# Seven products over pairs of query tiles for an attention output projection, with probabilities normalised ahead of their transposes

### What does this kernel compute?

```python
xn  = (x - mean(x)) / sqrt(var(x) + 1e-5)
q, k, v = split(xn @ w_qkv.T, 3)                 # 2048 x 512 each
attn = softmax(where(causal, (q @ k.T) * scale, -big))
s = (attn @ v) @ w_out.T + b_out                 # the output projection: 2048x512 by 512x1024
h = silu(xn @ (w_gate/127).T) * (xn @ (w_up/127).T)   # hidden 3072
g = silu(h @ (w_down/127).T)
out = x + s * g
```

### What was edited?

- The projection of two query tiles (a pair; 256 rows by 512 by 1024) becomes seven products of 128x256 by 256x512 halves, each 2 x 3 matmuls of 512 columns, where two tiles took 4 x 12 such matmuls. The left operands are the four blocks of the attention output and four sums of them (VectorE; the sums are over 256 columns), rounded to a high half (ScalarE) and a low one (VectorE). The right operands are blocks of the projection weights and their differences, prepared at the end of the first stage and the start of attention.
- Products 1, 2 and 6 of a pair stand in the iteration of the next even tile, 5, 7, 3 and 4 in that of the next odd one; for the last pair they follow the last value product, with the first product of the feed-forward part between 1 and 2.
- A pair's result is put together by one ScalarE copy and eight VectorE operations of 512 columns; it had been four.
- ScalarE multiplies each probability row by 1/rowsum, in place, before it is transposed; VectorE no longer does so after the projection. TensorE's transposes of tile i wait for that.
- Transposed blocks all go to one bank: each group of four waits until the group before has been split. The value product goes group by group, with the transposes of group g+2 behind the values of group g.
- Buffers are placed anew. Half of the feed-forward part's transposed input (xs) is now loaded only after the transposes of tile 14, where all was loaded before attention. The preparation of one weight unit moves from tile 1 to tile 3, of the next from 3 to 4.

```diff
-SP = 16.0
-SG = 1.0 / 16.0
+SP = 8192.0
+SG = 16.0 / (SA * SP)
...
+KP = 1.0 / (16.0 * SD)
+PSTEPS = [1, 2, 6, 5, 7, 3, 4]
+WSTEPS = [5, 6, 7, 1, 2, 3, 4]
...
+    def p_bank(p, pr):
+        last = p == NP - 1
+        if pr in (1, 2):
+            return 4 if last else 7
+        if pr in (5, 3):
+            return 7
+        return 6 if last else 5
...
-        for pr in range(2):
-            gp.dma_start(out=xs[:, pr], in_=xs_d.ap()[pr]).then_inc(on["dXS"], 16)
+        gp.dma_start(out=xs[:, 1], in_=xs_d.ap()[1]).then_inc(on["dXS"], 16)
         for u in range(8, NATT):
             prep_load(u)
-        gp.wait_ge(on["av_mm"], NT)
+        gp.wait_ge(on["tr_mm"], groups_to(NT - 2))
+        gp.dma_start(out=xs[:, 0], in_=xs_d.ap()[0]).then_inc(on["dXS"], 16)
+        gp.wait_ge(*p_done(NP - 1, 4))
+        gp.wait_ge(on["x4q"], NP - 2 + NP)
         gp.wait_ge(on["dS0"], 16 * NP)
+        gp.wait_ge(on["dS1"], 16 * NP)
...
         def turn(i, g):
-            te.wait_ge(on["sm_exp"], i + 1)
-            before = turn_before(i, g)
-            if before is None and g:
-                te.wait_ge(on["x4q"], NP - 2)
-            elif before is None:
+            te.wait_ge(on["sm_nrm"], i + 1)
+            if i == 0:
                 te.wait_ge(on["v_lo"], 2 * NP)
             else:
-                te.wait_ge(on["p_lo"], before)
+                te.wait_ge(on["p_lo"], turn_no[i, g])
             pf = pf_first[i] if i < 2 else pfull[i % 2]
             for j in range(4 * g, min(4 * g + 4, i + 1)):
-                ins = te.transpose(bank(4 + g % 2)[:, (j - 4 * g) * 128:(j - 4 * g + 1) * 128], pf[:, j * 128:(j + 1) * 128], ident)
+                ins = te.transpose(bank(4)[:, (j - 4 * g) * 128:(j - 4 * g + 1) * 128], pf[:, j * 128:(j + 1) * 128], ident)
             ins.then_inc(on["tr_mm"], 1)
 
-        def values(i):
-            if i:
-                te.wait_ge(on["oa_lo"], i)
-            else:
+        def values(i, g):
+            if g == 0 and i:
+                te.wait_ge(on["oa_f"], i)
+            elif g == 0:
                 te.wait_ge(on["qk_lo"], 4 * NP - 3)
-            for j in range(i + 1):
-                if j % 4 == 0:
-                    te.wait_ge(on["p_lo"], turn_no[i, j // 4] + 1)
+            te.wait_ge(on["p_lo"], turn_no[i, g] + 1)
+            for j in range(4 * g, min(4 * g + 4, i + 1)):
                 for m in range(KQ):
                     o = bank(6)[:, m * 128:(m + 1) * 128]
                     ds = slice(m * 128, (m + 1) * 128)
-                    for q, (va, pa) in enumerate(three([vtk[0][:, j, ds], vtk[1][:, j, ds]], [pT[i % 2][0][:, j], pT[i % 2][1][:, j]])):
+                    for q, (va, pa) in enumerate(three([vtk[0][:, j, ds], vtk[1][:, j, ds]], [t[:, j] for t in pT_of(i)])):
                         ins = mm(o, va, pa, j == 0 and m == 0 and q == 0, j == i and q == 2, shared=True)
-            ins.then_inc(on["av_mm"], 1)
-
-        def project(i, n2):
-            cols = slice(n2 * 512, (n2 + 1) * 512)
-            te.wait_ge(on["oa_lo"], i + 1)
-            if i == 0 and n2 == 0:
-                te.wait_ge(on["wo_lo"], KQ)
-                te.wait_ge(on["x3q"], NP - 2)
-            elif i + 1 < NT:
-                te.wait_ge(on["pj_st"], 2 * i + n2)
+            if g == blocks(i) - 1:
+                ins.then_inc(on["av_mm"], 1)
+
+        def project(p, pr):
+            last = p == NP - 1
+            if pr == 1:
+                te.wait_ge(on["oe_lo"], p + 1)
+                if p == 0:
+                    te.wait_ge(on["x3q"], NP - 2)
+                elif last:
+                    te.wait_ge(on["p_lo"], len(turn_order))
+                else:
+                    te.wait_ge(on["x3q"], NP - 2 + p)
+            elif pr == 2:
+                te.wait_ge(on["s1q"], NP - 2 + p + 1)
+            elif pr == 6:
+                te.wait_ge(on["sum_lo"], NP + p + 1)
+                if p == 0:
+                    te.wait_ge(on["x4q"], NP - 2)
+                elif last:
+                    te.wait_ge(on["oa_f"], NT)
+                else:
+                    te.wait_ge(on["x4q"], NP - 2 + p)
+            elif pr == 5:
+                if last:
+                    te.wait_ge(on["x3q"], NP - 2 + p)
+                else:
+                    te.wait_ge(on["c11p"], p + 1)
+            elif pr == 7:
+                te.wait_ge(on["u2q"], NP - 2 + p + 1)
+            elif pr == 3:
+                te.wait_ge(on["s15q"], NP - 2 + p + 1)
             else:
-                te.wait_ge(on["p_lo"], len(turn_order))
-            oa = oaT[i % 2]
-            for kc in range(KQ):
-                for q, (a, w) in enumerate(three([oa[0][:, kc], oa[1][:, kc]], [wo[0][:, kc, cols], wo[1][:, kc, cols]])):
-                    ins = mm(bank(pj_bank(i, n2)), a, w, kc == 0 and q == 0, kc == KQ - 1 and q == 2)
-            ins.then_inc(on["pj_mm"], 1)
+                te.wait_ge(on["x7q"], NP - 2 + p + 1)
+            if p == 0:
+                te.wait_ge(on["wq_lo"], 8 + WSTEPS.index(pr) + 1)
+            for kc in range(2):
+                acts = [oaop[:, hl, LEFT[pr], kc * 128:(kc + 1) * 128] for hl in range(2)]
+                for q, (a, w) in enumerate(three(acts, [t[:, kc] for t in wo[pr]])):
+                    ins = mm(bank(p_bank(p, pr)), a, w, pr in (1, 6, 5) and kc == 0 and q == 0, kc == 1 and q == 2, shared=True)
+            ins.then_inc(on["pr_mm"], 1)
...
+        values(0, 0)
+        for i in range(1, NT):
+            p = i // 2 - 1
+            turn(i, 0)
+            if i + 1 < NT:
                 scores(i + 1)
-            if i:
-                for g in range(min(2, blocks(i))):
-                    turn(i, g)
-                project(i - 1, 0)
-                for g in range(2, blocks(i)):
-                    turn(i, g)
-            values(i)
-            if i:
-                project(i - 1, 1)
-        project(NT - 1, 0)
-        project(NT - 1, 1)
+            if blocks(i) > 1:
+                turn(i, 1)
+            if p >= 0:
+                for pr in ((5, 7) if i % 2 else (1,)):
+                    project(p, pr)
+            for g in range(blocks(i)):
+                values(i, g)
+                if g + 2 < blocks(i):
+                    turn(i, g + 2)
+            if p >= 0:
+                for pr in ((3, 4) if i % 2 else (2, 6)):
+                    project(p, pr)
+        project(NP - 1, 1)
+        product(0, 0, 0)
+        for pr in PSTEPS[1:]:
+            project(NP - 1, pr)
...
+        def wo_sum(n):
+            if n == 1:
+                ve.wait_ge(on[f"dB{B11}"], 32)
+                ve.wait_ge(on[f"dB{B12}"], 32)
+                ve.wait_ge(*qk_done(NP - 2, 4))
+                ve.wait_ge(*q_kept(NP - 2))
+                ve.tensor_tensor(wot, wof[B12], wof[B11], ALU.subtract).then_inc(on["wt_sum"], 1)
+            elif n == 2:
+                ve.wait_ge(on[f"dB{B22}"], 32)
+                ve.wait_ge(on["wq_lo"], 8 + 1)
+                ve.tensor_tensor(wot, wof[B22], wot, ALU.subtract).then_inc(on["wt_sum"], 1)
+            elif n == 3:
+                ve.tensor_tensor(wof[B12], wof[B22], wof[B12], ALU.subtract).then_inc(on["wt_sum"], 1)
+            else:
+                ve.wait_ge(on[f"dB{B21}"], 32)
+                ve.wait_ge(on["wq_lo"], 8 + 2)
+                ve.tensor_tensor(wot, wof[B21], wot, ALU.subtract).then_inc(on["wt_sum"], 1)
+
+        def wo_split(n):
+            pr = WSTEPS[n]
+            ve.wait_ge(on["wq_hi"], 8 + n + 1)
+            ve.scalar_tensor_tensor(wo[pr][1], wo_src(pr), SD, wo[pr][0], ALU.mult, ALU.subtract).then_inc(on["wq_lo"], 1)
...
+        def inv_row(i):
+            ve.wait_ge(on["sm_exp"], i + 1)
             if i >= 2:
-                ve.wait_ge(on[f"dS{i % 2}"], 16 * (i // 2))
-            elif i == 1:
-                ve.wait_ge(on["dQs0"], 16 * NP)
-                ve.wait_ge(on["dQs1"], 16 * NP)
-            ve.scalar_tensor_tensor(stl[i % 2][:, cols], bank(pj_bank(i, n2)), invr[i % 2], b_bc[:, cols],
-                                    ALU.mult, ALU.add).then_inc(on["pj_st"], 1)
-
-        def wo_split(kc):
-            ve.wait_ge(on["wo_hi"], kc + 1)
-            ve.scalar_tensor_tensor(wo[1][:, kc], wof[kc], SD, wo[0][:, kc], ALU.mult, ALU.subtract).then_inc(on["wo_lo"], 1)
-
+                ve.wait_ge(on["sm_nrm"], i - 1)
+            ve.reciprocal(invr[i % 2], rsum[i % 2]).then_inc(on["inv_r"], 1)
+
+        def even_lo(p):
+            ve.wait_ge(on["oe_hi"], p + 1)
+            ve.tensor_tensor(oaop[:, 1, 0:2], oaf[:, 0:2], oaop[:, 0, 0:2], ALU.subtract).then_inc(on["oe_lo"], 1)
+
+        def odd_sums(p):
+            a11, a12, a21_, a22, t1, t2, t3, t4 = (oaf[:, k] for k in range(8))
+            ve.wait_ge(on["oa_f"], 2 * p + 2)
+            if p:
+                ve.wait_ge(on["sum_lo"], NP + p)
+            own.mark(ve.tensor_tensor(t1, a21_, a22, ALU.add))
+            ve.tensor_tensor(t3, a11, a21_, ALU.subtract)
+            ve.wait_ge(own.sem, own.n)
```

(320 more changed lines are left out.)

94 lines of the change are left out of this document (43 added, 51 removed), and 2 rows, old and new, of the table EARLY_SUMS.

### What did one profiled run look like?

The page is one execution under the profiler, slowest core; times in us unless marked ns, Lnnn a source line. Parts: engine busy times, 40 slices in busy tenths (PEclk is TensorE's granted clock), DMA queues, the critical chain, the costliest instruction groups (busy, mean ns, idle before and its releaser), DMA issues.

```text
span 1438.5 us, 31390 instructions; the slowest of 8 cores (1434.6 to 1438.5 us)
## 1 busy us (share of the span) xinstructions
PE 1413.9 (98%) x12652; PEld 1055.9 (73%) x12652; DVE 757.4 (53%) x1075; ACT 355.8 (25%) x472; POOL 70.8 (5%) x134
## 2 busy tenths in 40 slices
PE   5999999999999999999999999999999999999997
PEld 3887887766676778888646888746888745888743
DVE  6887664554444332756413666514665613575613
ACT  5553432311121111322201222201232301232201
POOL 0000000000000000100002000002000002000002
PEclk9999999999999999999999999999999999999999
DMA  9459864798766356955779555679555679655543
GB/s 272 155 126 287 248 174 137 169 284 218 221 168 170 95 173 193 267 153 155 209 221 295 155 154 153 197 214 306 164 155 153 183 223 293 182 155 152 148 131 117
DMA packets 82319, 274.28 MB, mean 191 GB/s; under 512 B 9345, under 2 KB 9601, under 8 KB 78466
## 3 DMA queue, kind: packets, MB, share of 16 engines
q1 hardware_dynamic: 65810, 195.46, 44.7%
q0 software_dynamic: 14496, 73.41, 19.5%
q10 hardware_dynamic: 1872, 3.41, 0.9%
HBM read 222.43 MB, written 68.68 MB: 202 GB/s over the span
## 4 chain that ended last, share of the span: by engine, by line
PE 95%; DVE 2%; issue 1%; ACT 1%; DMA 0%; DVEq 0%; POOLq 0%; ACTq 0%
PE ps L520 93%; PE ps L645 1%; PE ps L528 1%; ACT xt L1325 0%; DMA xt<-x 0%; DVE wql L870 0%; DVE xr L921 0%; DVE st L877 0%; DVE st L878 0%; ACT wqh L1308 0%; ACT qst L1307 0%; DVE qst L937 0%; ACT xr L1307 0%; DVE wvl L866 0%; DVE vspan L1021 0%
## 5 line engine op out<-in xcount | busy, mean ns | idle before, releaser
L520 PE MATMUL ps<-xs,ring 128*128 128x256 f16 x5376 | 587.5, 273 | 0.0
L520 PEld LDWEIGHTS ps<-xs,ring 128*128 128x128 f16 x5376 | 526.0, 98 | 61.7
L520 PE MATMUL ps<-ring,hA_hi 128*128 128x512 f16 x672 | 254.7, 379 | 0.0
L520 PE MATMUL ps<-ring,hA_lo 128*128 128x512 f16 x672 | 254.7, 379 | 0.0
L520 PE MATMUL ps<-xr,wqh 128*128 128x128 f16 x1728 | 147.0, 219 | 1.5 <-DVE q_s L956 1.5
L520 PE MATMUL ps<-xr,wql 128*128 128x128 f16 x864 | 145.8, 219 | 0.0
L520 PEld LDWEIGHTS ps<-xr,wqh 128*128 128x128 f16 x1728 | 133.5, 98 | 4.5 <-issue 1.6
L520 PEld LDWEIGHTS ps<-ring,hA_lo 128*128 128x128 f16 x672 | 65.8, 98 | 78.9
L520 PEld LDWEIGHTS ps<-ring,hA_hi 128*128 128x128 f16 x672 | 65.8, 98 | 78.8
L1307 ACT ACTIVATE hA_hi<-fh 128x1536 f16<-128x1536 f32 (+1 forms) x48 | 81.3, 1693 | 50.4 <-DVE fh L1181 50.4
L520 PE MATMUL ps<-pT_hi,v_hi 128*128 128x128 f16 x544 | 92.0, 219 | 0.8 <-issue 0.8
(11 more groups left out here) (165 smaller groups left out, 1535.2 us busy)
## 6 DMA issues: line engine op xcount, KB each, us to landing
ring<-wst_scr SPq DMA_DIRECT2D x252, 512.0 KB, 3.8
xs_scr<-xr POOLq DMA_DIRECT2D x8, 1792.0 KB, 8.1
xs<-xs_scr POOLq DMA_DIRECT2D x8, 1792.0 KB, 18.0
pb<-wprep POOLq DMA_DIRECT2D x13, 1024.0 KB, 10.6
wst_scr<-tb SPq DMA_DIRECT2D x52, 256.0 KB, 4.2
wst_scr<-pb SPq DMA_DIRECT2D x39, 256.0 KB, 3.6
xt<-x SPq DMA_DIRECT2D x16, 512.0 KB, 8.4
sscr<-stl SPq DMA_DIRECT2D x16, 512.0 KB, 4.5
```

The costliest lines, as they stand in the source:

```text
L520: return te.matmul(out, lhsT, rhs, start=start, stop=stop, skip_group_check=shared)
```

### How fast was the old version?

| | before |
|---|---|
| median of 3 runs | 1439.53 us (1439.13 to 1500.01) |
| the profiled execution: time, span | 1440.29 us, 1438.5 us |
| spans of the 8 cores | 1434.6 to 1438.5 us |
| TensorE busy, share of span | 98% |
| VectorE, ScalarE, GpSimd busy | 53%, 25%, 5% |
| chain of waits that ended last | 95% TensorE |

### What was expected?

The prediction took attention to be bound by TensorE: 10.4 us of matmuls removed and 5 us of stalls given back make -5.4 us, so 1434 us, with a range of 1427 to 1442 us.

### Did it help?

The kernel now needs 0.79% more time.

The changed kernel takes 1450.13 us (median of 6 runs) where the kernel before takes 1439.10 us in the same comparison: a ratio of 1.0079, 95% interval 1.0067 to 1.009, about 11 us slower. The profiled execution took 1451.62 us, with a span of 1450.1 us on core 1, the slowest; the spans of its cores reach from 1441.7 to 1450.1 us, where those of the kernel before lay within 4 us.

The account below looks back on a forecast made before the run.

Parts of the forecast that it names:

- about 5 us of new stalls: Attention: time given back by new TensorE waits in the first tiles and at the end, estimated at 5 us in sum.
- The step that failed: Attention: ScalarE and VectorE have room for added sums, splits and a ScalarE pass per row, off the path setting the end.
- The 10.4 us that were removed: Projection: each of 8 pairs gets 42 matmuls instead of 48, at 0.216 us each, so 10.4 us go.
- Stalls in the first tiles: Tile 2's scores to transposes: about 2.5 us of stall; elsewhere in first tiles, with seven weight operands split, about 1 us.
- The end of attention: Last odd tile: copy, sums and two roundings, 5 to 6 us, against some 4.3 us of products: 1 to 2 us stall.
- The late half of xs: Load sharing DMA engines with first ring loads lands after TensorE wants it; a 15 us stall would make 1449 us.

### Why was the prediction wrong?

It said 1434 us, 5 us faster: 10.4 us of projection matmuls less, about 5 us of new stalls. Measured was 1450.1 against 1439.1 us, outside its range of 1427 to 1442. With a second set of result buffers the time would be 1441.7 us (the ratio below times 1439.1), so about half of the 16 us between forecast and result is the wait for a store, for which the forecast had no term; the other half is mostly stalls that it had sized too small, the clock, and a rest that stays open.

- **Main cause of the outcome: the wait for the result store, which the prediction did not have.** The change collects a pair of query tiles in one pair of result buffers. The next pair's product 1 comes as early as the start of the tile in which the store of the pair before is issued, and ScalarE's copy of it, the first write into the buffer, must wait for that store to land. On the slowest core ScalarE waited 24.9 us for stores in five places, up to 9.1 us at a time, with the exponential of the next tile behind it in program order and TensorE's product 2 waiting for it. TensorE waited 8.3 us for this copy and 2.4 us for work queued behind it, of 19.3 us in all. With a second set of buffers and nothing else moved but the waits that guard them, the kernel took 1.0018 times the time before (1.0005 to 1.0031) where the change took 1.0079 (1.0067 to 1.009): about three quarters of the loss. In mean spans of cores at full clock it is 7.3 us of 8.9, or 6.6 of 8.1 if the kernel before is taken on the changed kernel's chip.
- **The step that failed** is the sentence that ScalarE and VectorE have the room for the added work, which put its cost at nothing. By busy time they do (ScalarE 14.1 of 50 us, VectorE 27.7 of 50 in the stretch with the longest wait), but an engine that works in order and waits for a DMA is not free, whatever its busy share. The prediction looked at durations and at data chains and at no buffer's reuse, though the diff has the copy of product 1 wait for `dS1`, the semaphore of the store.
- **The 10.4 us that were removed: right.** 48 matmuls are gone, and twelve of the remaining ones still take 2.59 us in a full stream (293.63 to 296.22 us, core 1), 0.216 us each. With second result buffers and without the normalisation and four operand splits the kernel was 4.0 us faster on average per core than before; 10.4 us less the 6.0 us by which its waits exceed those before is 4.4.
- **Stalls in the first tiles: right mechanism, too small.** Forecast were 2.5 us for the short chain from tile 2's scores to its transposes and 1 us elsewhere; the trace of core 1 shows 2.25 and 1.67 us within that chain (waits for tile 1's low half and for tile 2's normalised rows) and 1.46 and 1.12 us at tile 0 and at tile 2's values, 6.5 in all against 3.5. The normalised rows, with what depends on them, cost about 3 us (mean span 1441.8 against 1444.8 us without and with them). The splitting of four weight operands, one of which stands ahead of tile 1's low half on VectorE, cost 1.4 to 2.0 us.
- **The end of attention: right size, wrong reason.** Forecast were 1 to 2 us for the sums and roundings of the last tile; TensorE waited 2.34 us, but for the copy behind the store of the pair before. With the second buffers no wait was left there. That the size came out near was luck.
- **One bank for the transposes** was not priced at all. It is hidden wherever scores stand between the first two groups; tile 15 has no next tile whose scores could stand there, and TensorE waited 1.9 us (and 0.6 us once in tile 14). No run gave the second bank back, so what it is worth was not tested.
- **The late half of xs**, named as the strongest way to the other side, did not happen: no wait of TensorE for it appears on any core. TensorE waited for DMA at second hand elsewhere, through the copy behind the result stores.
- **The clock, without a term in the forecast.** After the wait of 4.45 us the granted clock fell: it was 0.55 from 354 to 357 us, and matmuls of 512 columns came 0.43 us apart instead of 0.22, which is the lower of the two levels (1.2 instead of 2.4 GHz). By the rows below (0.91 over 4 us and 0.55 over 3) this one stall cost another 1.7 us. After the wait of 2.34 us at the end the clock was 0.72 from 557 to 563 us, again 1.7 us.

```profile
350.00:354.00 4.00, 1.27 (x5) 0.59 (x6) 1.31 (x3) 1.69 (x3) 0.53 (x1) 0.91 0.69 131
354.00:357.00 3.00, 3.00 (x9) 1.05 (x8) 2.90 (x6) 2.10 (x3) 0.00 (x0) 0.55 0.91 159
357.00:362.00 5.00, 5.00 (x27) 2.49 (x26) 2.13 (x4) 0.76 (x2) 0.00 (x0) 1.00 0.94 204
```

These rows are stretches of the changed kernel on core 1: us, busy us by engine (TensorE first), granted clock, DMA share and GB/s.

The sum for core 1, whose span grew by 12.0 us (1438.1 to 1450.1): 10.4 us less of matmuls, 18.2 us more of waits from 262 to 600 us (19.3 against 1.1) but 1.3 us less before (14.2 against 15.5), and 3.4 us of lower clock, together 9.9. The last 2.1 us are not accounted for. Waits are counted against modelled ends of matmuls, which may hide a little of each; this was not tested.

### What carries over to other kernels?

When a change makes one buffer hold more and be stored less often, look at how soon after the store's issue the next write stands, not at how often it is stored: here the stores landed about as fast as before (median 6.1 against 5.5 us), only the distance to the next write had shrunk. Look at what stands behind that write on its engine; a copy that waits for a DMA holds the softmax of the next tile with it. And before reordering a full DMA queue in favour of one wait, ask which other load moves back: with the result stores put ahead of the weight stores they landed sooner (median 3.4 against 5.4 us on one core), but TensorE then waited for rows held up by a late weight load, and of the 7.3 us that a second set of buffers gave, this gave 1.4 at most.

### What did the runs show of the hardware?

- A stall of 4.45 us of TensorE had a price beyond itself: the granted clock behind it was 0.55 over 3 us. The length of the one wait did not decide it: in the same execution the fastest core (core 2, 1441.7 us) waited 2.36 us at this place and its clock was then 0.57 over 348 to 352 us, while core 7 waited 3.69 us and kept 1.00.
- Shorter waits close together can do the same. On core 0 waits of 1.46, 2.25 and 1.02 us between 270 and 286 us went with a clock of 0.52 over 283 to 289 us; on core 1 waits of 1.46, 2.25 and 1.67 us at the same places left it at 1.00. Of the changed kernel's eight cores two lost clock here.
- Spans spread with the DMA waits: the kernel before kept its cores within 4 us (1434.6 to 1438.5), the changed one spread over 8 us (1441.7 to 1450.1) though every core runs the same program. As the metric is the slowest core, waits that differ from core to core cost more than their mean.
